# GpSimd's indirect stores of edge attributes tied to the progress of the sort and of the attention

**Profiler page.** How to read it: one execution, slowest core, us unless ns; L and a number is a source line. 1 busy time by engine, 2 the same in 40 slices (tenths; PEclk the granted TensorE clock), 3 DMA queues, 4 the chain that set the end, 5 groups by cost and what they waited for, 6 DMA issues and landing times.

```text
span 5192.4 us, 141187 instructions
## 1 busy us (share of the span) xinstructions
PE 4305.5 (83%) x50439; PEld 4199.3 (81%) x50440; DVE 4025.8 (78%) x7714; ACT 2693.3 (52%) x6900; POOL 3268.1 (63%) x2584
## 2 busy tenths in 40 slices
PE   1146666466999999979999998899999989998898
PEld 1145666466999999979999997899999969898896
DVE  6178888544777777769888887888888888787787
ACT  1079999734777777764333334433333353333334
POOL 0178888877777772007776773677767547676672
PEclk7567777687999999989999999999999999999998
DMA  9955444575777776448888886788888758787784
GB/s 117 321 165 164 163 163 161 198 257 190 252 246 252 249 245 176 152 132 275 273 267 274 279 273 195 239 270 280 264 263 271 257 173 272 248 272 245 248 271 141
DMA packets 665206, 1188.18 MB, mean 229 GB/s; under 512 B 152026, under 2 KB 489772, under 8 KB 664764
## 3 DMA queue, kind: packets, MB, share of 16 engines
q1 hardware_dynamic: 440732, 833.33, 50.3%
q10 hardware_dynamic: 142848, 181.89, 11.4%
q0 software_dynamic: 81184, 166.43, 10.4%
HBM read 966.87 MB, written 214.44 MB: 228 GB/s over the span
## 4 chain that ended last, share of the span: by engine, by line
PE 66%; POOL 17%; issue 7%; DVE 4%; SPq 4%; DMA 2%; ACT 1%; DVEq 0%; POOLq 0%; PEld 0%; PEldq 0%
PE ps L1683 23%; PE ps L1669 16%; POOL attr_by_slot L658 15%; PE ps L1599 11%; PE ps L1586 9%; PE ps L1693 6%; POOL unit_x L699 2%; SPq L497 1%; PE ps L1736 1%; DMA h_rows<-att 1%; PE ps L1738 0%; SPq L512 0%; DVE unit_x L1351 0%; DVE bn L1481 0%; DMA gy<-in_edge_attr,gidx 0%
## 5 line engine op out<-in xcount | busy, mean ns | idle before, releaser
L699 POOL DMA_INDIRECT unit_x<-gin_rows,unit_src x1449 | 1808.2, 1248 | 732.9 <-issue 447.6
L658 POOL DMA_INDIRECT attr_by_slot<-abuf,ridx x1080 | 1401.0, 1297 | 517.5 <-issue 328.0
L1683 PE MATMUL ps<-dst_hot,sums 128*128 128x128 f32 x10584 | 1547.8, 288 | 10.3 <-ACT sums L901 5.2
L901 ACT ACTIVATE sums<-sums 128x512 f32<-128x512 f32 x1512 | 831.6, 572 | 1368.8 <-DVE sums L1374 1357.6
L1683 PEld LDWEIGHTS ps<-dst_hot,sums 128*128 128x128 f32 x10584 | 1338.3, 196 | 12.8 <-ACT sums L901 9.2
L1669 PE MATMUL ps<-x_parts,src_turned 128*128 128x128 bf16 x15876 | 1172.1, 223 | 156.4 <-issue 119.9
L1669 PEld LDWEIGHTS ps<-x_parts,src_turned 128*128 128x128 bf16 x15876 | 1048.2, 101 | 183.9 <-issue 166.9
L1374 DVE TENSOR_TENSOR sums<-ps,sums 128x512 f32<-128x512 f32 x1512 | 905.7, 617 | 332.1 <-PE ps L1669 318.1
L1366 DVE TENSOR_TENSOR dst_hot<-iota_one,dl_slot 128x896 f32<-128x896 f32 x756 | 819.8, 1084 | 0.0
L810 ACT ACTIVATE val<-ps,val 128x128 f32<-128x128 f32 x2597 | 717.9, 375 | 183.1 <-DVE val L1217 183.1
L1599 PE MATMUL ps<-val,src_hot 128*128 128x129 f32 x5194 | 695.4, 283 | 1.2 <-DVE sums L1157 0.7
(11 more groups left out here) (239 smaller groups left out, 4391.7 us busy)
## 6 DMA issues: line engine op xcount, KB each, us to landing
sums<-attr_by_slot SPq DMA_DIRECT2D x756, 448.0 KB
src_turned<-rows_by_group SPq DMA_DIRECT2D x756, 224.0 KB
turned_hot<-rows_by_block ACTq DMA_DIRECT2D x392, 384.0 KB
attr_by_slot<-zeros SPq DMA_DIRECT2D x36, 3136.0 KB, 16.8
unit_attr<-in_edge_attr SPq DMA_DIRECT2D x204, 448.0 KB, 4.4
abuf<-in_edge_attr SPq DMA_DIRECT2D x72, 960.0 KB
unit_x<-gin_rows,unit_src POOLq DMA_INDIRECT x1449
attr_by_slot<-abuf,ridx POOLq DMA_INDIRECT x1080
```

Of the source, the lines that this page charges most:

```text
L658: pool.indirect_dma_start(out=attr_table, out_offset=bass.IndirectOffsetOnAxis(ap=ridx[:, g, t0 + t:t0 + t + 1], axis=0), in_=abuf[:, k % ...
L699: pool.indirect_dma_start(out=unit_x[:, k % 2, t, :], out_offset=None, in_=gin_rows[n], in_offset=bass.IndirectOffsetOnAxis(ap=unit_src[:, ...
L901: act.activation(attr[:, first:first + tiles, :], attr[:, first:first + tiles, :], ACT.Relu).then_inc(s_msg, 1)
L1683: ins = pe.matmul(ps[:, 7, 0:WINDOW], attr[:, b, :], dst_hot[:, c % HOTS, b % G_TILES, :], start=(b == 0), stop=(b == BLOCKS - 1))
```

**Old kernel.**

| | us |
|---|---|
| median of 3 runs | 5193.02 (5189.06 to 5201.85) |
| profiled execution, its own time | 5195.27 |
| its span | 5192.4 |
| TensorE busy (matmul) | 4305.5 (83%) |
| VectorE busy | 4025.8 (78%) |
| GpSimd busy | 3268.1 (63%) |
| of it the 1080 stores, line 658 | 1401.0 |
| ScalarE busy | 2693.3 (52%) |

**Reference program.**

```python
h = relu(layernorm(x))
# attention: one score for each edge, summed by src
score = (h @ W)[src] @ a_src + (h @ W)[dst] @ a_dst
e = exp(-leaky_relu(score, 0.2)) * edge_weight
x = x + elu(segment_sum(e[:, None] * (h @ W)[dst], src) / segment_sum(e, src))
h = relu(layernorm(x))
for i in range(3):
    msg = relu(h[src] + edge_attr)              # 200000 x 128
    h = h + segment_sum(msg, dst)
    h = relu(bn(h @ W1[i] + b1[i]))
    h = bn(h @ W2[i] + b2[i])                   # and relu, but for the last layer
return x + h
```

**Modification.** Each of the first 34 halves of stores waits for sorted groups, half k for 3k/2 of them, rounded down. Of the later halves each single tile waits for the attention: two chunks for three tiles, counted from the end of the first three blocks.

```diff
@@ -99,6 +99,7 @@
 LOADS_THEN = 34
+PACE = 3, 2
@@ -654,7 +655,14 @@
                 pool.wait_ge(s_ridx, g + 1)
                 if k % 2 == 0 and g % FILL == 0:
                     pool.wait_ge(s_fill[g // FILL], 16 * min(FILL, BUCKETS - g))
+                if k < LOADS_THEN:
+
+                    pool.wait_ge(s_rowc, k * PACE[0] // PACE[1])
                 for t in range(n):
+                    if k >= LOADS_THEN:
+
+                        chunks = ((k - LOADS_THEN) * HALF_T + t) * PACE[1] // PACE[0]
+                        pool.wait_ge(s_added, A_CHUNKS * LEFT_AT + chunks + A_SLOTS)
                     pool.indirect_dma_start(
                         out=attr_table, out_offset=bass.IndirectOffsetOnAxis(ap=ridx[:, g, t0 + t:t0 + t + 1], axis=0),
                         in_=abuf[:, k % 2, t, :], in_offset=None).then_inc(s_scat[k % 2], 16)
```

**Estimate beforehand.** GpSimd, issuing 34 halves of stores before the left-over round's gathers, was taken to bound the kernel up to 1206 us. 24 late stores at 1.27 us add 31 us to 5193, giving 5224 us, range 5203 to 5242.

**Effect.** Change in run time: +0.56%.

| | before | after |
|---|---|---|
| median | 5192.72 us (10 runs, 5185.46 to 5201.85) | 5224.53 us (9 runs, 5210.35 to 5231.15) |
| ratio | | 1.0056, 95% interval 1.0045 to 1.0068 |
| profiled execution / its span | 5195.27 / 5192.4 us | 5222.17 / 5220.4 us |

The change makes the kernel 0.56% slower; the interval is 23 to 35 us. The medians differ by 31.8 us, the two profiled spans by 28.0 us.

A forecast was written before the change was run, and what follows sets the result against it.

The forecast's parts named there:

- GpSimd bounds this stretch: Up to 1206 us GpSimd must issue 34 halves of stores before gathering for the left-over round; TensorE idles 51.5 us.
- a late round moves the end by as much: At the left-over round: whatever delays store 510 by some time moves the kernel's end by as much.
- only the first waits bind: Half 1 waits until 310.9 us; afterwards one half per 21.2 us is allowed, GpSimd needs 32, so pace never binds.
- The price of the late start: Half 2 starts 52 us late: 24 stores at 2.13 us, made up after the sort at 1.27 us each, 31 us.
- The strongest way to no loss: Sort freed of GpSimd from 248 to 311 us delivers groups earlier, stores run faster; about 5198 us; within 0.3%: chance 0.15.
- the later waits move nothing: Beside the attention, stores 511 to 1080 at 1.5 per chunk end near 2235 us, before the attention; time unmoved.

**Why the prediction was right.**

**The main cause.** GpSimd issues the stores in halves of 15. The change is slower because half 1, the second of them, waits 61 us for the first sorted group. GpSimd's first 510 stores (34 halves) are the path up to the left-over round, the attention's round for the left-over edges, which needs GpSimd's gathers behind those stores. When the sort nears its end, at 1000 us, 21 stores fewer are out than before; at 1.26 us each they delay the round by 26.5 us, and the kernel by 23 to 35 us. With that wait alone the kernel took 5223.8 us, with the full change 5224.5. With every wait but those of the first seven halves it took 5191.7 us, against 5195.8 without any.

**That GpSimd bounds this stretch** was right, and so was that a late round moves the end by as much. TensorE stood idle for 51.5 us before the left-over round in the old kernel and for 70.6 us in the new one. The delay of 26.5 us at that round was 27.2 us at the attention's last matmul (begun at 2312.8 us instead of 2285.6) and 28.0 us at the end of the span. With the gathers four halves earlier the kernel was 0.64% faster (0.46 to 0.82%) than the old one on the same chip, and the idle time was 14 us. There the change's waits beside the sort, with their pause of 59 us, cost 3.6 us by the medians, no longer 28 to 32: the pause counts only while GpSimd is the last to be ready for that round.

**That only the first waits bind** was right. The prediction had half 2, the third, at 342 us; it began at 341.1. After it GpSimd needs some 32 us for a half, and the pace would allow one every 21 us.

**The price of the late start** was forecast as 24 stores at 1.27 us, 31 us. The trace has 21 missing stores and 26.5 us. The step that was a little off is the conversion of 51 us into stores at one rate, 2.13 us each: in the new kernel the sort began and ended some 3 us earlier (last group copied at 1009.4 us instead of 1012.3), and from 900 to 1000 us GpSimd issued 50 stores instead of 46. With half 1's wait alone the last group was copied at 1014.3 us, 24 stores were missing and the round was 28.9 us late, so this much is the spread between executions. The end of the sort is where the loss is fixed, since a store costs 1.26 us there and a pause before it is repaid at that price. The medians differ by 31.8 us, and the interval of 23 to 35 us holds both numbers; that the forecast of 5224 us met the median of 5224.5 so closely is in part luck. What the run has beyond the 26.5 us, 1.5 us in the profiled spans, was not traced further.

**The strongest way to no loss**, a sort that runs ahead once GpSimd is silent, did not show. The groups came 3.7 us earlier than in the old kernel, but with the first seven halves left free, and so without the pause, they came as early (307.1 us against 306.8). The stores beside the sort went at 46 per 100 us (500 to 600 us), against 47 before.

**That the later waits move nothing** was right. With the 570 waits beside the attention kept and only the first seven halves freed, the kernel took 5191.7 us against 5195.8. In the full change the last store was issued at 2225.8 us, the attention's last matmul begins at about 2313 us, and TensorE did 1375 matmuls per 100 us beside 59 stores and 1376 beside 74. The prediction put the last store at 2235 us.

One thing was not foreseen. The first three blocks of the attention ended at 1171.6 us instead of 1164.3 (the round's start less TensorE's idle time before it). With the stores later, SyncE's clearing of the table (it writes zeros to it, in 36 pieces) was later too: four of the pieces are issued from 999.9 us on instead of two. In that stretch, 1000 to 1170 us, the DMA engines moved 50.97 MB instead of 45.93, and TensorE's block inputs are among it. This cost nothing, since GpSimd came later still. That the clearing is its cause is only argued, and one trace speaks against it: with the first four halves free three pieces were issued after 1000 us and the engines moved 47.70 MB in that stretch, yet the three blocks ended at 1160.2 us, earlier than in the old kernel. Over all kernels run here this end lay between 1159 and 1173 us.

**What to carry to other kernels.**

A producer that runs ahead of its pace is not waste if a later consumer waits for its last item: before a stream is paced, look for the wait that its end releases, and count the items that must be out by then. A pace whose average rate is harmless can still cost by its first term, so compute when each of the first few waits is met, not only the slope. What a pause costs is the number of items that are missing where the engine becomes cheap again, times the cheap price: here a pause that put half 2 off by 51 us left 21 stores missing and cost 26.5 us, and one of 24 us left 9 missing and cost 11.3 us. Both were measured in this kernel alone.

**What the runs showed of the hardware.**

The issue of an indirect store costs GpSimd 0.96 us, but 3.0 to 4.4 us when it begins while VectorE is already in one of two long instructions of the sort. The timeline of the kernel after, VectorE and GpSimd only:

```profile
603.48 4.03 DVE L1091 TENSOR_TENSOR field<-blk_hot,fld 128x7350 bf16<-128x7350 bf16 x1
603.49 0.96 POOL L666 DMA_INDIRECT attr_by_slot<-abuf,ridx  x1 [0.30 <-issue]
604.75 3.58 POOL L666 DMA_INDIRECT attr_by_slot<-abuf,ridx  x1 [0.30 <-issue]
...
611.07 3.43 DVE L1114 TENSOR_TENSOR_SCAN scan<-keep_mask,blk_hot 128x1568 bf16<-128x1568 bf16 x1
611.17 4.09 POOL L666 DMA_INDIRECT attr_by_slot<-abuf,ridx  x1 [0.30 <-issue]
```

The store begun at 604.75 us ends at 608.33, 0.82 us after the VectorE instruction; the one begun at 611.17 ends at 615.26, 0.76 us after the scan. The store begun together with the first VectorE instruction was not held. From 300 to 1000 us 98 stores began more than 0.05 us after the start of one of these two instructions and before its end, 50 in the one and 48 in the other; all were held, and each ended 0.76 to 0.85 us after the VectorE instruction. The 30 that began within 0.02 us of its start took 0.96 us. The Trainium skill (SBUF — State Buffer, "Who interferes with whom") says that a VectorE instruction with two inputs in SBUF contends with a GpSimd instruction that reads SBUF. The held stores agree with that. The same section reports a probe in which `tensor_tensor` did not stall DMAs from GpSimd; here a `TENSOR_TENSOR` of 4.03 us held an indirect store for some 2.6 us, so for these stores the measurement decides.

The other surprise is what was not there: 15 stores fewer per 100 us and 20 GB/s less of DMA traffic beside the attention (230 against 250) left TensorE at the same 1375 matmuls, with the granted clock at 1.00 in both.
